# A Perceiver layer on one core: rounded products of 512 columns issued as two of 256, ten homes for the last batch's probabilities, weight sums in the loop

### Which function is being tuned?

```python
def reference(x, ctx_1024, ...):
    x = x + _L0_xattn_ref(_layernorm(x), ctx_1024, Wq, Wk, Wv, Wo, bo)   # softmax(q k^T / 8) v, then Wo
    x = x + _L0_attn_ref(_layernorm(x), ...)                             # causal self-attention
    x = x + _L0_ffn_ref(_layernorm(x), w_gate, w_up, w_down)
    return x

def weight_quant(w):
    scale = 1.0 / jnp.clip(jnp.mean(jnp.abs(w)), EPS, None)
    q = jnp.clip(jnp.round(w * scale), -1.0, 1.0) / scale
```

### What was edited?

Three things are changed.

- Each score and context product of 512 columns is issued as two, of columns 0 to 255 and 256 to 511, with the same stationary operand. Only the first half of the first product of a bank has `start`.
- The last batch's high and low probability parts have ten homes: six in `ct_hi` and `ct_lo`, which hold the transposed context until the last scores are done, and four in `pt_hi` and `pt_lo`. In the last batch the split of the sums of the batch before moves from step 3 to step 6.
- The three feed-forward weights are laid out on the host as one array of six parts. In each loop pass one part (512 KB) is loaded to the memory of `up8`, and VectorE adds up its absolute values. The loop of the load queue now runs over 6 passes, the first pair of batches stands before it. The scales are made at step 3 of the last batch instead of at its end.

```diff
@@ in the set-up
+        def parts(b, par, t):
+            if not ends(b):
+                return pt_hi[:, home(par, t), :], pt_lo[:, home(par, t), :]
+            if in_context(t):
+                i = t - 1 if t <= 6 else t - 10
+                return ct_home[0][i], ct_home[1][i]
+            i = 3 if t == 0 else t - 7
+            return pt_hi[:, i, :], pt_lo[:, i, :]
@@ load queue
-            with sp.Fori(0, NB // 2 - 1) as i:
-                for par in (0, 1):
-                    batch(i * 2 + par, True, True)
+            batch(0, True, True)
+            batch(1, True, True)
+            with sp.Fori(0, PAIRS - 2) as i:
+                sp.wait_ge(wabs_ok, i + 1)
+                sp.dma_start(w_part, a["w_ffn"][i, :, :]).then_inc(ld_part, 16)
+                batch(i * 2 + 2, True, True)
+                batch(i * 2 + 3, True, True)
@@ ScalarE, split_p
-                if not (starts(b) and t < 3):
+                if ends(b):
+                    if 1 <= t <= 6:
+                        act.wait_ge(score_ok, NB * NT)
+                    elif t == 0:
+                        act.wait_ge(pv_ok, b * NT - 2)
+                    else:
+                        act.wait_ge(pv_ok, b * NT if t <= 9 else b * NT + (t - 8))
+                elif not (starts(b) and t < 3):
                     act.wait_ge(pv_ok, b * NT + (t - 2))
-                act.activation(pt_hi[0:n, home(par, t), :], prob[0:n, par, t, :], ACT.Copy).then_inc(pt_hi_ok, 1)
+                act.activation(parts(b, par, t)[0][0:n, :], prob[0:n, par, t, :], ACT.Copy).then_inc(pt_hi_ok, 1)
@@ VectorE, batch
-                    if t == 3 and not starts(b):
+                    if t == (3 if more_n else 6) and not starts(b):
                         split_acc(b - 1, 1 - par, 1)
...
-                    if last and NT * par + t in W_SUM_AT:
-                        n, half = W_SUM_AT[NT * par + t]
-                        dve.wait_ge(ld_f[n], 16)
-                        dve.tensor_reduce(w_abs[:, n, half:half + 1], w_raw[n][:, half * F:(half + 1) * F], AX.X,
-                                          ALU.add, apply_absolute_value=True).then_inc(wabs_ok, 1)
-                    if last and par == 0 and t == 4:
+                    if isinstance(b, int) and b == 1 and t == 4:
+                        dve.memset(w_abs[:, :], 0.0).then_inc(wabs_ok, 1)
                         key_masks()
+                    if par == 1 and t == 7 and not isinstance(pair, int):
+                        dve.wait_ge(ld_part, pair * 16)
+                        dve.tensor_reduce(w_abs[:, bass.ds(pair - 1, 1)], w_part, AX.X, ALU.add,
+                                          apply_absolute_value=True).then_inc(wabs_ok, 1)
@@ TensorE, scores
                     for k in range(KD):
-                        last = pe.matmul(o[0:n, :], c_t[:, k, u * P:u * P + n], q[:, par, k, :],
-                                         start=(i == 0 and k == 0), stop=(i == 2 and k == KD - 1))
+                        for half in (slice(0, NQ // 2), slice(NQ // 2, NQ)):
+                            last = pe.matmul(o[0:n, half], c_t[:, k, u * P:u * P + n], q[:, par, k, half],
+                                             start=(i == 0 and k == 0 and half.start == 0), stop=(i == 2 and k == KD - 1),
+                                             skip_group_check=True)
@@ TensorE, pv
-                    for i, (c_n, p_t) in enumerate(((cn_hi, pt_hi), (cn_hi, pt_lo), (cn_lo, pt_hi))):
-                        last = pe.matmul(acc_ps[2 * par + k][:, :], c_n[0:n, t, k * P:(k + 1) * P], p_t[0:n, h, :],
-                                         start=(t == 0 and i == 0), stop=(t == NT - 1 and i == 2), skip_group_check=True)
+                    for i, (c_n, p_t) in enumerate(((cn_hi, p_hi), (cn_hi, p_lo), (cn_lo, p_hi))):
+                        for half in (slice(0, NQ // 2), slice(NQ // 2, NQ)):
+                            last = pe.matmul(acc_ps[2 * par + k][:, half], c_n[0:n, t, k * P:(k + 1) * P], p_t[0:n, half],
+                                             start=(t == 0 and i == 0 and half.start == 0),
+                                             stop=(t == NT - 1 and i == 2), skip_group_check=True)
@@ TensorE, batch
+                    if not more_n and t == 1:
+                        pe.wait_ge(bank_free, used(pair, 9))
+                        pe.wait_ge(wabs_ok, PAIRS - 1)
+                        pe.wait_ge(masks_ok, 3)
+                        pe.matmul(score_ps[0][:, 0:6], ones[:, :], w_abs[:, :], start=True, stop=True
+                                  ).then_inc(wsum_ok, 1)
```

More of the change, by code:

```diff
@@ L41, in perceiver_layer @@
     HO = P // AD
-    F = a["w_gate"].shape[1]
+    F = a["w_ffn"].shape[2]
     FT = F // P
@@ L116, in perceiver_layer @@
                 heads[:, :, PW:2 * PW].bitcast(BF16)]
+        w_part = up8[:, :].bitcast(F32)
         bias_qkv = sb("bias_qkv", [P, 3, KD])
@@ L125, in perceiver_layer @@
         ones = sides[:, P:2 * P].bitcast(F32)
-        w_abs = sb("w_abs", [P, 3, 2])
+        w_abs = sb("w_abs", [P, 6])
         w_sum = sb("w_sum", [P, 3])
@@ L254, in perceiver_layer @@
         ld_b = sem("ld_b")
+        ld_part = sem("ld_part")
         ld_bo2 = sem("ld_bo2")
@@ L333, in home, with ends, in_context @@
             return i % 3 if i < 2 * NT - 8 else (i - (2 * NT - 8)) % 4
+        ct_home = [[c[:, :, :].rearrange("p k m -> p (k m)")[:, i * NQ:(i + 1) * NQ] for i in range(6)] for c in (ct_hi, ct_lo)]
+        def ends(b):
+            return isinstance(b, int) and b == NB - 1
+        def in_context(t):
+            return 1 <= t <= 6 or t >= 10
+        def parts(b, par, t):
[6 more added lines that the diff above has]
+            return pt_hi[:, i, :], pt_lo[:, i, :]
         @block.sync
@@ L408, in load_square, with load_ffn @@
                     sp.dma_start(to, a[name].rearrange("(k p) n -> p k n", p=P)).then_inc(ld_sq[n], 16)
[L410 to L415, removed]
+            def load_ffn(n):
                 sp.wait_ge(pv_ok, (NB - 2) * NT + 4 * (n + 1))
                 sp.wait_ge(added, (NB - 2) * NA + 4 * n + 3)
-                load_ffn(n, name)
+                sp.dma_start(w_raw[n].rearrange("p (h c) -> p h c", h=2),
+                             a["w_ffn"][2 * n:2 * n + 2, :, :].rearrange("h p c -> p h c")).then_inc(ld_f[n], 16)
             sp.wait_ge(t_lo_ok, NB * NC - 1)
@@ L425, in _ @@
             load_n(NB - 2, 3)
-            ffn(0, "w_gate")
+            load_ffn(0)
             next_n(NB - 2, 0)
             next_n(NB - 2, 1)
-            ffn(1, "w_up")
+            load_ffn(1)
             next_n(NB - 2, 2)
@@ L432, in _ @@
             load_n(NB - 1, 3)
-            ffn(2, "w_down")
+            load_ffn(2)
             sp.wait_ge(n_lo_ok, NB * NG)
@@ L464, in split_p @@
             def split_p(b, par, t):
-                n, at = cols(t), home(par, t)
+                n = cols(t)
+                hi, lo = parts(b, par, t)
                 pool.wait_ge(pt_hi_ok, b * NT + (t + 1))
-                pool.tensor_tensor(pt_lo[0:n, at, :], prob[0:n, par, t, :], pt_hi[0:n, at, :].bitcast(F32),
+                pool.tensor_tensor(lo[0:n, :], prob[0:n, par, t, :], hi[0:n, :].bitcast(F32),
                                    ALU.subtract).then_inc(pt_lo_ok, 1)
@@ L662, in batch @@
                         split_p(b + 1, 1 - par, t + 2 - NT)
-                    if t in (0, 3) and not starts(b):
-                        split_acc(b - 1, 1 - par, t // 3)
+                    if t in (0, 3 if more_n else 6) and not starts(b):
+                        split_acc(b - 1, 1 - par, 0 if t == 0 else 1)
                     if t == NT - 1:
@@ L756, in round_weights @@
                 act.wait_ge(wscale_ok, 1)
+                act.wait_ge(ld_f[n], 16)
                 act.activation(w_raw[n], w_raw[n], ACT.Copy, bias=ROUND, scale=w_scale[:, n:n + 1]).then_inc(wround_ok, 1)
@@ L924, in take_heads @@
                                       ALU.mult).then_inc(heads_ok, 1)
-            W_SUM_AT = {7: (0, 0), 8: (0, 1), 12: (1, 0), NT + 1: (1, 1), NT + 4: (2, 0), NT + 7: (2, 1)}
             def key_masks():
@@ L994, in batch @@
                         take_heads(pair - 1, t - 5, loop_pair[t - 5])
-                    if last and NT * par + t in W_SUM_AT:
-                        n, half = W_SUM_AT[NT * par + t]
-                        dve.wait_ge(ld_f[n], 16)
-                        dve.tensor_reduce(w_abs[:, n, half:half + 1], w_raw[n][:, half * F:(half + 1) * F], AX.X,
-                                          ALU.add, apply_absolute_value=True).then_inc(wabs_ok, 1)
-                    if last and par == 0 and t == 4:
+                    if isinstance(b, int) and b == 1 and t == 4:
+                        dve.memset(w_abs[:, :], 0.0).then_inc(wabs_ok, 1)
                         key_masks()
+                    if par == 1 and t == 7 and not isinstance(pair, int):
+                        dve.wait_ge(ld_part, pair * 16)
```

(20 more changed lines are left out.)

### What did one profiled run look like?

One profiled execution on the slowest core, in us unless ns is written; L12 is line 12 of the kernel. 1 busy time (PEld: TensorE's weight loads), 2 busy tenths in 40 slices (PEclk: granted clock), 3 DMA queues, 4 the chain that ended last, 5 costly groups with the idle time before them and its releaser, 6 DMA issues.

```text
span 837.4 us, 14076 instructions
## 1 busy us (share of the span) xinstructions
PE 791.5 (95%) x4350; PEld 631.9 (75%) x4354; DVE 603.3 (72%) x1008; ACT 578.6 (69%) x955; POOL 548.3 (65%) x390
## 2 busy tenths in 40 slices
PE   6999999999999999999999999999999988989975
PEld 5767788877887788778877887787878766866753
DVE  5446777777777767776767777777777995886674
ACT  3658687878786867677777877787777665545542
POOL 3478777868796879687969796878687672123120
PEclk9999999999999999999999999999999999999997
DMA  6332222222222223131313231314132320000000
GB/s 207 113 99 67 90 79 80 79 80 79 78 78 78 79 77 98 59 103 54 104 54 104 66 110 55 105 53 117 40 120 75 113 85 1 2 1 13 14 1 25
DMA packets 51247, 61.53 MB, mean 73 GB/s; under 512 B 6912, under 2 KB 37904, under 8 KB 51216
## 3 DMA queue, kind: packets, MB, share of 16 engines
q1 hardware_dynamic: 51216, 61.13, 24.4%
HBM read 60.07 MB, written 1.05 MB: 73 GB/s over the span
## 4 chain that ended last, share of the span: by engine, by line
PE 76%; DVE 8%; issue 6%; POOL 5%; ACT 3%; DMA 1%; POOLq 0%; DVEq 0%; ACTq 0%
PE low L1280 31%; PE high L1310 28%; PE low L1267 3%; PE high L1331 2%; POOL pt_lo L467 2%; PE low L1339 2%; PE low L1477 1%; POOL cn_lo L461 1%; PE low L1296 1%; DVE prob L1092 1%; POOL ct_lo L454 1%; PE high L1590 1%; PE high L1320 1%; DVE nmax_a L1089 1%; PE high L1339 1%
## 5 line engine op out<-in xcount | busy, mean ns | idle before, releaser
L467 POOL TENSOR_TENSOR pt_lo<-prob,pt_hi 128x512 fp32r<-128x512 f32 (+1 forms) x208 | 270.4, 1301 | 137.6 <-ACT pt_hi L617 137.0
L868 DVE TENSOR_TENSOR top<-low,top 128x512 f32<-128x512 f32 (+1 forms) x176 | 121.1, 688 | 118.6 <-ACT prob L605 116.8
L605 ACT ACTIVATE prob<-low 128x512 f32<-128x512 f32 x192 | 114.6, 597 | 129.5 <-PE low L1280 129.1
L1310 PE MATMUL high<-pt_hi,cn_hi 128*128 128x512 f32 (+1 forms) x416 | 167.4, 402 | 4.3 <-POOL pt_lo L467 4.3
L1310 PE MATMUL high<-pt_lo,cn_hi 128*128 128x512 f32 (+1 forms) x416 | 163.6, 393 | 0.0
L1310 PE MATMUL high<-pt_hi,cn_lo 128*128 128x512 f32 (+1 forms) x416 | 163.5, 393 | 0.0
L881 DVE TENSOR_TENSOR prob<-prob,low 128x512 f32<-128x512 f32 (+1 forms) x208 | 140.8, 677 | 1.6 <-PE low L1296 1.6
L617 ACT ACTIVATE pt_hi<-prob 128x512 fp32r<-128x512 f32 (+1 forms) x208 | 131.6, 633 | 13.6 <-PE high L1310 4.7
L1280 PE MATMUL low<-qp_hi,ct_hi 128*128 128x512 f32 (+1 forms) x416 | 134.3, 404 | 4.2 <-DVE qp_lo L907 3.4
L610 ACT ACTIVATE prob<-prob 128x512 f32<-128x512 f32 (+1 forms) x208 | 129.8, 624 | 10.7 <-DVE prob L881 10.5
L1280 PE MATMUL low<-qp_hi,ct_lo 128*128 128x512 f32 (+1 forms) x416 | 130.6, 395 | 0.0
(11 more groups left out here) (193 smaller groups left out, 975.7 us busy)
## 6 DMA issues: line engine op xcount, KB each, us to landing
raw_t<-in_ctx_t SPq DMA_DIRECT2D x48, 512.0 KB, 3.7
raw_n<-in_ctx_nat SPq DMA_DIRECT2D x48, 512.0 KB, 3.8
raw_t<-in_ctx_t SPq DMA_DIRECT2D x16, 65.0 KB, 2.0
raw_n<-in_ctx_nat SPq DMA_DIRECT2D x16, 65.0 KB
prob<-in_w_gate SPq DMA_DIRECT2D x1, 1024.0 KB, 4.8
prob<-in_w_up SPq DMA_DIRECT2D x1, 1024.0 KB, 4.8
prob<-in_w_down SPq DMA_DIRECT2D x1, 1024.0 KB, 5.5
out<-xs SPq DMA_DIRECT2D x8, 128.0 KB, 1.7
```

The source lines that it names most:

```text
L467: pool.tensor_tensor(pt_lo[0:n, at, :], prob[0:n, par, t, :], pt_hi[0:n, at, :].bitcast(F32), ALU.subtract).then_inc(pt_lo_ok, 1)
L605: act.activation(prob[0:n, par, u, :], from_[0:n, :], ACT.Copy).then_inc(raw_ok, 1)
L868: dve.tensor_tensor(top[0:n, :], from_[0:n, :], prob[0:n, par, 0, :] if u == 1 else top[0:n, :], ALU.max).then_inc(bank_free, 1)
L1310: last = pe.matmul(acc_ps[2 * par + k][:, :], c_n[0:n, t, k * P:(k + 1) * P], p_t[0:n, h, :], start=(t == 0 and i == 0), stop=(t == NT - 1 ...
```

### How long did it take before?

| | |
|---|---|
| time, median of 3 runs | 835.85 us (834.3 to 835.92) |
| profiled execution: its time, its span | 839.4 us, 837.4 us |
| TensorE matmul busy | 791.5 us, 95% of the span, 4350 matmuls |
| weight loads busy | 631.9 us, 75%, 4354 loads |
| VectorE, ScalarE, GpSimd busy | 72%, 69%, 65% |
| chain that ended last | TensorE 76%, VectorE 8%, issue 6%, GpSimd 5%, ScalarE 3% |
| six groups of score and context products | x416 each, 2,496 in all |
| 130 to 630 us: TensorE busy, granted clock | 98.7% to 99.3% of each 100 us, 1.00 |
| 660 to 670, 690 to 700 us: granted clock | 0.83, 0.86 |

### What did the forecast say?

The prediction took TensorE, busy 95% of the span, to bound the loop. It summed 835.85 - 10 (halves) - 4 (last pair, net) to about 822 us, with a range of 814 to 831 us.

### Did it help?

New time over old: 1.0185, so slower.

The changed kernel takes 852.44 us (median of 4 runs, 849.73 to 853.88) against 835.08 us for the kernel before in the same comparison: a ratio of 1.0185, 95% interval 1.0159 to 1.0211. It is slower by 17.4 us between the medians, 13 to 18 us by the interval, where 822 us was predicted. The profiled execution has a span of 850.2 us, against 837.4 us before.

What follows compares the result with a forecast made beforehand.

Steps and rivals of the forecast that it cites:

- the pace of a half: Loop's score and context products: 256-column halves run as fast as the head outputs, taking about 10 us off the path.
- The rival that the prediction named: Loop halves: second weight load not hidden, each pair 0.005 us dearer, about 844 us; slower by over 0.2% given 0.09.
- the last pair: Last pair of batches: ten homes and weight sums moved into the loop cut TensorE's waits, 4 us net.
- three waits: TensorE in the last pair: 1.71 and 1.83 us for low parts, 2.07 us for row maximum; 4.5 of 5.6 us counted.

### Why was the prediction wrong?

**The main cause.** Issuing each fp32r product of 512 columns as two of 256 costs time instead of saving it: with whole products put back and all else as changed the kernel took 837.87 us instead of 852.44 us, so the halves cost 14.6 us, 5.8 ns for each of the 2,496 products. Six score products went from 1.38 us whole to 1.41 us in halves, six context products from 1.38 to 1.43 us, on an engine that is busy in 99% of the loop.

**The step that failed: the pace of a half.** The prediction read that twelve 256-column products of the head outputs took 1.36 us in the loop of the kernel before, 113 ns each, and expected the halves to run at that pace, for a gain of 10 us. The row was right, the transfer was not. In the changed kernel the halves take 118 to 120 ns, and the very same head outputs 118 ns. With only the scores in halves, the head outputs, which follow score halves, ran at 118 ns; with whole score products ahead of them, at 113 ns. With only the scores in halves, the score halves themselves stood behind whole context products and took 118 ns all the same. So 113 ns was the pace of the head outputs behind whole score products, and not the pace of a 256-column product, nor of any short run of them behind whole products. The trace before held a warning. The sums, four products of 256 columns behind the same whole score products, started 118 ns apart, and the head outputs outside the loop, behind sixteen 256-column products, took 117 to 119 ns in 23 steps from 712.43 to 715.14 us:

```profile
391.29 0.40 PE L1320 MATMUL high<-acc_hi,sides 128*128 128x256 f32 x2
...
391.76 0.40 PE L1310 MATMUL high<-pt_hi,cn_hi 128*128 128x512 f32 x1
```

```profile
708.75 3.72 PE L1339 MATMUL high<-raw_t,heads 128*128 128x256 f32 x16
712.12 0.59 PE L1331 MATMUL high<-acc_hi,wv_hi 128*128 128x256 f32 x2
712.55 0.40 PE L1331 MATMUL high<-acc_lo,wv_hi 128*128 128x256 f32 x2
...
715.14 1.91 PE L1553 MATMUL low<-ident,prob 128*128 128x128 f32 x16
```

The gain was also sized a little high: six whole context products were read as 1.39 us, right behind head outputs, where 1.38 us is their median in the loop, so that even at 113 ns the halves would have earned about 8 us, an estimate, and not 10.

The Trainium skill, "TensorE: Matmul & The Clock Gate", section "Back-to-back issue gap", gives, as the gap of an isolated warm matmul, 262 cycles for 256 columns and 518 for 512: two halves would cost 6 cycles, 2.5 ns, more than the whole, an estimated 6 us over 2,496 products. The sign is that of the runs, the size isn't: they show 5.8 ns a product. For bf16 the trace before agrees with the page's 262 cycles: sixteen 256-column products with a weight load each took 1.74 us (758.90 to 760.64), 109 ns apart.

**The rival that the prediction named** was that the weight load of the second half isn't hidden, at 0.005 us a pair, 844 us in all. The price was nearly exact (5.8 ns), and the moved masks, below, are the rest of the way to 852 us. The reason holds only in part, so that price was partly luck. With weight loads of 64 instead of 128 columns in the context products, and half of their output rows, their halves came down from 119 to 114 ns; the same in the score products left these at 117 to 118 ns. Doing all left halves first, so that in the scores no tile is loaded twice in a row, gained nothing (854.26 us in one run). What holds the score halves is open, and so is whether it was the shorter load or the fewer output rows that freed the context halves.

**What the sum left out: the masks.** The change also moved the masks and key biases of the self-attention from the last pair of batches into the second batch. The prediction didn't price that. With them put back alone the kernel took 845.34 us instead of 852.44: 7.1 us. The four runs of either kernel don't overlap (843.97 to 847.70 and 849.73 to 853.88 us), and with whole products the masks cost 7.1 us as well (837.87 against 830.76 us). In the changed kernel two VectorE operations on 128 x 2 elements took 1.19 and 2.21 us, each ending within 0.03 us of a long GpSimd operation; the maximum behind them came late, TensorE waited 3.43 us for its score bank, and after that wait its granted clock was 0.50, 1.2 GHz, for 5 us. In the last pair the same operations took 1.18 and 0.22 us and TensorE had room. The Trainium skill, "GPSIMD Engine Reference", section "1. Specifications", says that GpSimd's SBUF interfaces are shared with VectorE, with contention when VectorE runs in a two-port mode or has two SBUF inputs. The ends that coincide fit that; which mode these operations ran in no run here shows.

**What held: the last pair, in its size.** The prediction counted 4 us net for ten homes and for the weight sums in the loop: 4.5 of the 5.6 us of three waits, less 0.5 us. Without the halves and with the masks back, the kernel took 830.76 us against 835.74 us before: 5.0 us gained (ratio 0.9927, 0.9904 to 0.995). Which waits went was forecast less well. The wait for the row maximum fell from 2.07 to 0.78 us and one of the two waits for low parts went away, but the other grew from 1.71 to 2.07 us, so the three gave 2.8 us. The rest was not in the sum: TensorE's wait for VectorE at the end of the last batch fell from 1.44 to 0.18 us, one more wait of 0.28 us for low parts went away, and the traces show one stretch of lower granted clock (0.83 over 10 us) where the kernel before had two (0.83 and 0.86). That the total came within 1 us is in part luck. The traced execution of the kernel before took 839.4 us, 4 us over the median, so its second stretch may not be in every execution; and the ten homes and the early sums were not tried apart. The six loads of 512 KB and six sums of 1.21 us in the loop cost nothing: with whole products the loop kept its distance from the kernel before within 0.1 us over twelve batches.

Together: 14.6 + 7.1 - 5.0 = 16.7 us, against 17.4 us between the medians of the two kernels in their own comparison (852.44 and 835.08 us).

### What carries over to other kernels?

The pace of these products was a property of their stream, not of their shape alone. Before lending the pace of one group to another, look for every group of that shape in the trace and see what ran ahead of each; here the four-product group at 118 ns spoke against the twelve-product group at 113. A split of a matmul whose stationary tile is loaded again has to earn something elsewhere; here it cost 5.8 ns a product and earned nothing. And price every line that a diff moves, also one of a few elements: it costs what the engine loses at its new place, here 7.1 us for two VectorE operations that ran beside a busy GpSimd.

### What did the runs show of the hardware?

- fp32r products with a weight load each, at a granted clock of 1.00: 512 columns start 226 to 236 ns apart (median 231), 256 columns 113 to 121 ns. bf16 with 256 columns: 109 ns.
- The same twelve 256-column products (the head outputs) ran at 113 ns in every pass behind whole score products and at 117 to 118 ns in every pass behind score halves, through all twelve. Score halves behind whole context products ran at 118 ns. What carries the difference over twelve products is open.
- Loads of 64 columns instead of 128 took context halves from 119 to 114 ns and left score halves at 117 to 118 ns.
- A wait of 3.43 us of TensorE was followed by 5 us at a granted clock of 0.50; wait and clock together with what followed came to 7.1 us.
- Operations of VectorE on two elements a row took up to 2.21 us beside GpSimd operations of 1.28 and 2.17 us.
